# A fused state-space and attention block: the next image's statistics and the next scan's inputs loaded at other places

**Profiler page.** How to read it: one execution, slowest core, us unless ns; L and a number is a source line. 1 busy time by engine, 2 the same in 40 slices (tenths; PEclk the granted TensorE clock), 3 DMA queues, 4 the chain that set the end, 5 groups by cost and what they waited for, 6 DMA issues and landing times.

```text
span 10590.9 us, 176490 instructions
## 1 busy us (share of the span) xinstructions
PE 7876.2 (74%) x54832; PEld 2567.1 (24%) x54832; DVE 7511.7 (71%) x6473; ACT 6471.5 (61%) x11834; POOL 6348.9 (60%) x4464
## 2 busy tenths in 40 slices
PE   4576568887688866887688876888768874888658
PEld 1122222222222222222222222222222221222212
DVE  0788658885688946887488956888568875888530
ACT  2343238784577836876477845777357762777468
POOL 0677637783587835876277844777357763777320
PEclk7565579897798977988788987999878885899679
DMA  2555525653356525655156533565245551565200
GB/s 60 162 181 193 160 65 186 192 183 99 121 185 189 181 62 161 193 182 171 52 182 187 190 119 103 185 191 183 70 148 186 183 181 35 184 189 177 86 26 19
DMA packets 768716, 1537.21 MB, mean 145 GB/s; under 512 B 85528, under 2 KB 412996, under 8 KB 758800
## 3 DMA queue, kind: packets, MB, share of 16 engines
q1 hardware_dynamic: 767760, 1525.52, 46.3%
HBM read 1272.74 MB, written 252.44 MB: 144 GB/s over the span
## 4 chain that ended last, share of the span: by engine, by line
PE 34%; issue 19%; DVE 14%; ACT 10%; DMA 10%; POOL 6%; SPq 6%; ACTq 0%; DVEq 0%; POOLq 0%
PE ps L1720 6%; PE ps L1652 5%; PE ps L1586 4%; DMA job_u<-u_scratch 4%; PE ps L1640 4%; DVE rings L1345 4%; ACT probs_buf L1131 4%; DVE job_buf L1345 3%; DVE ps L1324 3%; POOL hc_buf L904 2%; DMA rep<-xd_scratch 2%; PE ps L1627 2%; PE ps L1811 2%; PE ps L1810 2%; PE ps L1669 1%
## 5 line engine op out<-in xcount | busy, mean ns | idle before, releaser
L1131 ACT ACTIVATE probs_buf<-ps 128x384 f32<-128x384 f32 x6912 | 3150.4, 491 | 1172.0 <-PE ps L1720 1105.9
L904 POOL TENSOR_TENSOR hc_buf<-rings,rep 128x768 f32<-128x768 f32 x1152 | 2094.8, 1818 | 1376.5 <-DVE rings L1345 1361.0
L1324 DVE TENSOR_TENSOR ps<-ps,rep 128x768 f32<-128x768 f32 x2304 | 2175.5, 944 | 762.5 <-PE ps L1628 624.0
L1720 PE MATMUL ps<-qp_buf,kp_buf 108*128 108x384 bf16 x6912 | 2281.6, 351 | 563.6 <-ACT probs_buf L1131 281.8
L904 POOL TENSOR_TENSOR hc_buf<-job_buf,rep 128x768 f32<-128x768 f32 x1152 | 2094.9, 1819 | 989.5 <-DVE job_buf L1345 985.2
L1652 PE MATMUL ps<-probs_buf,v_buf 128*13 128x384 f32 x13824 | 1589.0, 534 | 111.6 <-DVE att_buf L1363 79.2
L1640 PE MATMUL ps<-hc_buf,sum_states 128*32 128x144 f32 x24576 | 1492.0, 330 | 136.7 <-POOL hc_buf L904 136.7
L1627 PE MATMUL ps<-st_buf,pick_channel 96*128 96x512 bf16 x2304 | 1009.1, 438 | 697.9 <-DMA st_buf<-part_scratch 332.8
L1345 DVE TENSOR_TENSOR_SCAN job_buf<-rings,ps 128x768 f32<-128x768 f32 x768 | 1368.4, 1782 | 103.3 <-ACT rings L1118 59.0
L1720 PEld LDWEIGHTS ps<-qp_buf,kp_buf 108*128 108x128 bf16 x6912 | 649.9, 97 | 3044.1 <-ACT probs_buf L1131 2145.1
L1118 ACT ACTIVATE st_buf<-st_buf,a_cols 128x768 f32<-128x768 f32 x1152 | 1063.5, 927 | 339.1 <-DMA st_buf<-delta_scratch 338.9
(11 more groups left out here) (188 smaller groups left out, 8213.8 us busy)
## 6 DMA issues: line engine op xcount, KB each, us to landing
st_buf<-delta_scratch SPq DMA_DIRECT2D x1152, 384.0 KB
rings<-delta_scratch SPq DMA_DIRECT2D x1152, 384.0 KB
part_scratch<-job_buf SPq DMA_DIRECT2D x1152, 72.0 KB, 3.3
st_buf<-part_scratch SPq DMA_DIRECT2D x192, 432.0 KB, 7.1
rep<-xd_scratch SPq DMA_DIRECT2D x192, 384.0 KB
job_u<-u_scratch SPq DMA_DIRECT2D x192, 192.0 KB
delta_scratch<-job_buf SPq DMA_DIRECT2D x192, 192.0 KB, 4.8
qp_buf<-qk_scratch SPq DMA_DIRECT2D x864, 36.0 KB
```

The source lines that it names most:

```text
L904: pool.tensor_tensor(hc[tile % 2][:, chunk(kk, v)], h_ring[t % 2], rep_third(1, kk, v), ALU.mult).then_inc(s["hc_ready"], 1)
L1131: act.activation(probs[(m % 2) * HG + h], bank(slots["score", p]), ACT.Exp, scale=SCALE)\
L1324: dve.tensor_tensor(u_slot(t), u_slot(t), rep_third(0, kk, t % SPT), ALU.mult)\
L1720: pe.matmul(bank(slots["score", p]), k_parts[:, h, m * 128:(m + 1) * 128], q_ring[:, (kk * NS + q) % 2, h, :], start=True, stop=True).then ...
```

**Old kernel.**

| | us |
|---|---|
| median of 3 runs | 10566.79 (10554.76 to 10604.52) |
| profiled execution | 10593.03, span 10590.9 |
| PE busy | 7876.2 (74%) |
| DVE busy | 7511.7 (71%) |
| ACT busy | 6471.5 (61%) |
| POOL busy | 6348.9 (60%) |
| DMA, mean over the span | 145 GB/s |

**Task.**

```python
# layer 0 on gn(x), L = 2304, 192 inner channels, K = 4 directions, N = 16 states
xx, z = split(in_proj @ x)
xx = gelu(depthwise_conv3x3(xx) + b)
xs = [rows, columns, rows reversed, columns reversed] of xx
dts, B, C = split(x_proj[k] @ xs[k])
delta = softplus(dt_w[k] @ dts + dt_b[k])
h = h * exp(delta * A) + (delta * u) * B;  y = sum_n h * C + u * D   # for each position
out = out_proj @ (layernorm(sum of the four y) * gelu(z));  x = x + out
# layer 1 on gn(x)
q, k, v = depthwise_conv3x3(w_qkv @ x);  q, k normalized for each head (8 heads of 12)
x = x + w_proj @ (softmax(q k^T * scale) v)
```

**Change tried.** Five things are moved. (1) The next front's image is loaded ahead of the last direction, VectorE takes its statistics in the scan's last steps, TensorE and ScalarE their parts among the last of the attention, VectorE (GpSimd before) normalizes, and store and first chunk stand ahead of the loads of y; the output of the batch before is stored behind y's and u's loads; y's sum waits for y alone, u has a semaphore of its own. (2) The next scan's parts and five deltas are loaded inside "back", once the buffers are free, B's rows as soon as the keys are split, C's rows once v is transposed. (3) Keys are split ahead of queries, and each part is stored as soon as it is there. (4) The first queries and keys are loaded in steps 1 to 10 of the first stretch. (5) The odd projections alternate two banks and three stages, two for each norm, and v's transposes use five banks.

```diff
+SPLIT = (1, 0)
...
+FIRST_KEYS = (3, 7, 10)
...
-        half = [hc_buf[:, :].bitcast(BF16), y_acc[:, :].bitcast(BF16)]
+        half = [y_acc[:, :].bitcast(BF16), hc_buf[:, :].bitcast(BF16)]
...
+        odd_stage = [y_acc[:, L + i * PC:L + (i + 1) * PC] for i in range(3)]
...
+                    if ab is not None and i == 0:
+                        if t == 1:
+                            parts_stored(ab)
+                            load_queries(0, 0, 5)
+                        if t == 2:
+                            load_queries(0, 5, 9)
+                        if t in FIRST_KEYS:
+                            load_keys(0, FIRST_KEYS.index(t))
...
+            def store_part(b, o, r):
+
+                t = SPLIT[o]
+                sp.wait_ge(s[("a_s1", "a_s2", "a_s3")[r]], b * 2 + o + 1)
+                apart(sp)
+                sp.dma_start(qk_dram[t, :, r], parts[t][r]).then_inc(s[("q_stored", "k_stored")[t]], 16)
...
+            def enter(b):
+                if isinstance(b, int) and b == 0:
+                    for i in range(SPT):
+                        load_rep(b, 0, i)
+                    for n in range(LEAD):
+                        first_deltas(b * K, 0, n)
+                    first_parts(b)
+                    return
+                for o, r in ((0, 0), (1, 0), (0, 1), (1, 1)):
+                    store_part(b - 1, o, r)
+                sp.wait_ge(s["a_s3"], (b - 1) * 2 + 1)
+                apart(sp)
+                load_rep(b, 0, 0, (0,))
+                store_part(b - 1, 0, 2)
+                for i in range(1, SPT):
+                    load_rep(b, 0, i, (0,))
+                store_part(b - 1, 1, 2)
+                sp.wait_ge(s["v_tr"], b * 5)
+                apart(sp)
+                for i in range(SPT):
+                    load_rep(b, 0, i, (1,))
...
+            def before_enter(b, fb):
+
+                sp.wait_ge(s["tap_mult"], b * 18)
+                apart(sp)
+                first_parts(b)
+                for n in range(LEAD):
+                    if n == 3:
+                        if fb is not None:
+                            for i in range(4):
+                                store_odd(fb, i)
+                        sp.wait_ge(s["n_ss"], b * NORMS)
+                        apart(sp)
+                    first_deltas(b * K, 0, n)
+                if fb is not None:
+                    for i in (4, 5):
+                        store_odd(fb, i)
+
+            def directions(b, ab, more, fb):
                 for kk in range(K):
                     kidx = b * K + kk
                     if kk + 1 == K and more:
                         front_stored(b + 1)
+                        if fb is not None:
+                            front_step(fb, 0, 0)
...
-                if ab is not None:
-                    store_out(ab)
...
+                    front_step(fb, 0, 19)
+                sp.wait_ge(s["y_stored"], (b + 1) * (2 * NS * 256))
+                apart(sp)
+                if fb is not None:
+                    first_chunk(fb)
+                sp.dma_start(y[0], y_dram[0, 0:DA, :]).then_inc(s["y_loaded"], 16)
+                sp.dma_start(yt[0], y_dram[1, 0:DA, :]).then_inc(s["y_loaded"], 16)
+                for hf in range(2):
+                    p = slice(64 * hf, 64 * hf + 64)
+                    sp.dma_start(y[1][p, :], y_dram[0, DA:DI, hf * HL:(hf + 1) * HL]).then_inc(s["y_loaded"], 16)
...
+                sp.dma_start(u[0], of_batch(u_dram, b)[0, 0, 0:DA, :]).then_inc(s["u_loaded"], 16)
...
+                if not (isinstance(b, int) and b == 0):
+                    store_out(b - 1)
+                sp.dma_start(xres[:, :], a["x"][bass.ds(b, 1), :, :].rearrange("b c l -> (b c) l"))\
+                  .then_inc(s["xr_loaded"], 16)
+                if fb is not None:
                     front_chunks(fb)
+                if not (isinstance(b, int) and b == NB - 1):
+                    before_enter(b + 1, fb)
...
+                    if t == PROJ_EV and fb is not None:
+                        front_step(fb, 0, 14)
+                    if ab is not None:
+                        leftover((ab + 1) * STRETCHES, t, 0, 1)
...
-                        act.activation(nsq[n % 2], qkv[n // 2][:, (n % 2) * HL:(n % 2 + 1) * HL], ACT.Square)\
+                        act.activation(nsq[n % 2], qkv[SPLIT[n // 2]][:, (n % 2) * HL:(n % 2 + 1) * HL], ACT.Square)\
...
-                        project_out(fb, CHUNKS + n - 1)
-
-                if fb is not None:
-                    for i in range(3, CHUNKS):
-                        project_out(fb, CHUNKS + i)
+                        for i in (2 * n - 2, 2 * n - 1):
+                            project_out(fb, CHUNKS + i)
...
+            def front_norm(fb):
+
+                dve.wait_ge(s["f_std"], (fb + 1) * 2)
+                apart(dve)
+                dve.tensor_scalar(xs, xs, f_gn[:, 0:1], f_gn[:, 4:5], ALU.subtract, ALU.mult)\
+                   .then_inc(s["f_norm"], 1)
+
+            def front_sums(fb):
+
+                for t in range(3, 7):
+                    front_step(fb, 0, t)
...
+                    if kk + 1 == K and fb is not None:
+                        front_sums(fb)
                     for T in (2 * TG - 2, 2 * TG - 1):
                         y_evacuate(kidx, NS - 1, T, kk % 2)
                 if ab is not None:
                     leftover((ab + 1) * STRETCHES, COPY_O)
+                if fb is not None:
+                    front_step(fb, 0, 10)
...
-                    for t in range(BODY):
-                        front_step(fb, 0, t)
-                dve.wait_ge(s["y_loaded"], 144 * (b + 1))
+                    front_norm(fb)
+                dve.wait_ge(s["y_loaded"], 96 * (b + 1))
...
+                dve.wait_ge(s["u_loaded"], 48 * (b + 1))
...
+                for o, t in enumerate(SPLIT):
+                    dve.wait_ge(s["a_s1"], b * 2 + o + 1)
...
+                    values(o)
+                for o, t in enumerate(SPLIT):
+                    dve.wait_ge(s["a_r1"], b * 2 + o + 1)
+                    dve.wait_ge(s["a_s2"], b * 2 + o + 1)
+                    if o == 1 and fb is not None:
+                        for sem_o in f_xo:
+                            dve.wait_ge(sem_o, odd_count(fb) + 32)
...
+                for j in (2, 3, 4):
+                    values(j)
...
+                if fb is not None:
+                    front_step(fb, 0, 9)
+                if ab is not None:
+                    denominators(f, 0)
+                if fb is not None:
+                    front_step(fb, 0, 13)
+                if ab is not None:
+                    project(1, f, 1)
...
+                if not (isinstance(b, int) and b == 0):
+                    pe.wait_ge(s["pj_ev"], b * STRETCHES)
...
-                        ins = pe.transpose(ps[:, 5 - j % 2, col:col + C], qkv[2][:, m * 128:(m + 1) * 128],
+                        ins = pe.transpose(ps[:, 5 - j, col:col + C], qkv[2][:, m * 128:(m + 1) * 128],
```

More of the change, by code:

```diff
@@ L264, in build @@
         st_loaded = [sem(f"st_loaded{i}") for i in range(2)]
-        rep_loaded = [sem(f"rep_loaded{i}") for i in range(SPT)]
+        rep_loaded = [[sem(f"{n}_rows_loaded{i}") for i in range(SPT)] for n in ("b", "c")]
+        f_xo = [sem(f"f_xo{i}") for i in range(3)]
         ks_loaded = [sem(f"ks_loaded{i}") for i in range(SPT)]
@@ L386, in u_slot, with even_count, odd_count, norms_done @@
             return flat[:, U0 + t % 2 * 1024 + lo:U0 + t % 2 * 1024 + hi]
+        odd_stage = [y_acc[:, L + i * PC:L + (i + 1) * PC] for i in range(3)]
+        def even_count(fb):
+            if isinstance(fb, int) and fb < 2:
+                return 6 * fb
+            return fb * 6 + 6
+        def odd_count(fb):
+            if isinstance(fb, int) and fb == 0:
+                return 0
+            return fb * 32 - 32
+        def norms_done(fb):
+            if isinstance(fb, int) and fb < 2:
+                return 3 * fb + 1
+            return fb + 3
+        def stat_bank(fb):
+            return 1 if isinstance(fb, int) and fb == 1 else 2
         def front_bank(fb):
@@ L411, in batches @@
             enter(0)
-            directions(0, None, True)
+            directions(0, None, True, 2)
             back(0, 2)
@@ L464, in first_deltas, with load_rep @@
                 load_delta(kidx, kk, n)
-            def load_rep(b, kk, i):
+            def load_rep(b, kk, i, js=(0, 1)):
                 k = KS_ORDER[kk]
                 cc = SPT - 1 - i if k >= 2 else i
-                for j in range(2):
+                for j in js:
                     r = BC_ROWS[k] + N * j
@@ L597, in front_chunks @@
                 load_chunk(fb, 0)
+            def front_chunks(fb):
                 for c in range(CHUNKS):
@@ L602, in front_chunks, with store_odd @@
                     front_step(fb, c + 1, 23)
-                for f in (CHUNKS + 1, CHUNKS + 2):
-                    for t in range(BODY):
-                        front_step(fb, f, t)
```

(78 more changed lines are left out.)

97 lines of the change are left out of this document (46 added, 51 removed).

**Predicted.** It took two bare stretches per batch, the seams into the back part and into the scan, to carry the change: 10566.8 - 144 - 231 + 21 = 10212. It predicted 10213 us, range 10090 to 10350.

**Outcome.** Run time went down by 2.8%.

| | before | after |
|---|---|---|
| median, us | 10580.78 (10554.76 to 10604.52, 4 runs) | 10289.92 (10263.27 to 10294.99, 4 runs) |
| ratio | | 0.9721, 95% interval 0.9689 to 0.9752 |
| profiled execution's span | 10590.9 | 10285.2 |

The account below looks back on a forecast made before the run.

Parts of the forecast that it names:

- Queries, keys, deltas and parts leave the gap ahead of the scan: Seam from last splits into the scan: only C's rows still needed, near 5272, against VectorE's 5304.95; 33 us, seven times, 231 us.
- The front starts 33 us earlier: Seam into the back part: with x loaded and its statistics taken under the scan, first matmul near 4980, not 5013.40.
- The second chunk gains 20 us of them: Seam into the back part: its load, behind 7.7 MB at 232 GB/s, lands near 5011, 20 us before 5031.50.
- 24 us of it reach the end: Seam into the back part: 24 us gained in each of six batches that have a front behind them, 144 us.
- The first stretch gives back 3 us each: Scan's first stretch: eighteen more issues stand between the first deltas, costing 3 us each time, 21 us.
- The strongest way to end slower: Head starts are lost, and queries' and keys' issues with their landing starve the scan's first stretch, 7 x 27 us: 10755 us.

**Why the prediction was right, and which of its sizes were off.**

The forecast was 10213 us, a gain of 354 us, with a range of 10090 to 10350; measured was 10289.92 us, a gain of 291 us. The main cause of the measured gain is that the next scan's five deltas and two tiles of parts were loaded inside the back part and not behind the last split. With these loads put back alone, the kernel took 10425.84 us against 10289.92 us, 136 us more, nearly half of the gain, and the time from the last split to the scan's first multiply was 34.9 us and not 8.8. Before the change it was 44.7 us.

- *Queries, keys, deltas and parts leave the gap ahead of the scan: 33 us each time, seven times, 231 us.* The size was right, the gap fell by 35.9 us, 251 us in all, and deltas and parts made 26.1 us of it. The other 9.8 us came with the order of splits, stores and rows, by which SyncE reaches the parts' place 8.9 us sooner. That queries and keys were part of it was wrong: before the change TensorE waited 41.0 us for the parts, issued at 5286.47, and the queries followed only at 5289.08; and with their loads put back ahead of the first stretch the gap stayed at 8.5 us. I had taken C's rows as what remains in it. They do not hold the first multiply, but the fourth, which comes 6.7 us behind the third and not 2.8. What remains is 5 us where the loop over the batches does not turn and 10.5 to 12.8 us where it does, and the profile names no releaser for the latter.
- *The front starts 33 us earlier.* Right: the first front matmul came 25.3 us behind the scan's last multiply and not 57.7, 32.4 us.
- *The second chunk gains 20 us of them.* The size was right, 21.5 us (75.8 to 54.3), and the cause half right. I had its load wait in the queue for 7.7 MB at 232 GB/s. But it was not in the queue yet, for a wait in SyncE's program: the output's store, put behind y's and u's loads, took 18.43 us to land where it had taken 4.6, and the second chunk's load is issued only then. With that load issued ahead of the store the second chunk came 45.6 us behind the last multiply and not 54.3, and the kernel took 10218.01 us, 72 us less by the medians, of which the passages of the trace show 56. The bytes do count too: the load then needed 16.21 us. The Trainium skill, "DMA: Bandwidth & Descriptors", section "Two DMAs through the same engine are not ordered", says that within one queue of one DMA engine descriptors start in order; the traces agree, with 2.27 us for a chunk's load ahead of y's and 16.21 us for one behind.
- *24 us of it reach the end, in six batches, 144 us.* Somewhat too much. The centering came 16.4 us earlier and the last split 18.4 us earlier, 110 us in all. The order on the queue is the smaller part: with y's and u's loads ahead of the front's store and first chunk again, the store took 21.0 us against 7.4, but the centering came only 5.9 us later, and the kernel took 20 us more, 10309.91 us. The other 10.5 us stayed with the early x, its statistics under the scan, VectorE's normalization (1.66 us, where GpSimd took 8.75 us), the output's store behind y's loads and a sum of y that no longer waits for u. These were not run apart, and which of them carries it stays open.
- *The first stretch gives back 3 us each, 21 us.* This is the term that was mis-sized. The first stretch gave back 8.6 us, 60 us in seven scans. The other eleven took 3.5 us more in this trace, which makes 85 us in all; but in five variants that leave them alone they took from 0.8 us less to 1.8 us more than before the change, so the 25 us are not shown to be its doing. The tenth stretch, in which the next front's x is now loaded, is longer in all six kernels, by 1.8 to 3.1 us. I had priced the eighteen issues of queries and keys as SyncE's time. What costs is that the scan starts while the stores of the splits and the rows of B and C are still in the queue, so a load takes some 12 us from issue to landing (11.8 us for the keys), and an engine that works in its program's order stops for each that comes late: VectorE for GpSimd at C's rows, TensorE for the keys. Before, the same landings lay in the gap. With queries and keys loaded ahead of the first stretch again, the scan started just as early and its first stretch was 87.7 us, since the wait moved to the next direction's job load, 12.3 us. With the first keys ahead of the queries it moved to the queries and the job loads, with 84.4 us. So the give-back is not the keys' place, but the work that SyncE and the queue still owe. Loads that left this place altogether shortened gap and stretch together: 119.2 us before, 91.9 us after, and 113.2 us with deltas and parts put back alone, which is 149 of the 191 us that the seven scans gained there.
- *Not in the sum:* 19 us behind the last scan, 6 us in the seventh batch's passage and 3 us ahead of the first back part, 28 us, which made up for part of the 85 us.

The strongest way to end slower, starved first steps worth 27 us in each scan with no head start kept, had its mechanism right and its size wrong: both waits exist (8.6 us in a scan's first stretch and 10.9 us ahead of the second chunk) but are smaller than the head starts that they follow (35.9 and 32.4 us).

**What to carry to other kernels.**

Idle time between two stages that one queue feeds is best cut by loads that move to a stretch where the queue is nearly empty, in this case the convolution of the back part (a DMA share of 0.10 before the change, from 5100 to 5250 us), and by those loads first for which the critical engine waits; moving a load from just ahead of this stage to just inside of it only changed who waits. A store whose landing the issuing engine waits for belongs behind the loads that the critical engine needs next: here one such wait, for a landing of 18.4 us ahead of TensorE's next chunk, cost 56 us in six passages, some 12 of them by the clock, which the changed kernel could have had besides its 291. And a head start is to be priced by the end of the first stretch behind it, not by its first instruction.

**What the runs showed of the hardware beside this.**

The same instructions in the same program order run at different clocks from one passage to the next. Two passages of the kernel after, from the first gate projection to the last output projection (windows, as above; the sixth number behind the stretch is the granted clock):

```profile
3733.00:3762.00 29.00, 19.62 (x49) 5.95 (x48) 24.53 (x52) 9.27 (x16) 2.18 (x1) 0.91 0.00 1
4924.00:4967.00 43.00, 37.57 (x52) 10.26 (x52) 24.82 (x52) 10.83 (x19) 2.18 (x1) 0.50 0.00 1
```

In the second the clock is at 1.2 GHz throughout, in the first mostly at 2.4 GHz; a pair of matmuls (L1970) takes 1.65 us there and 0.91 us here. The matmuls of the 12 us ahead of it took 0.91 us a pair in both passages, with the same waits, and nothing in those rows tells the two apart. The Trainium skill, "TensorE: Matmul & The Clock Gate", section "Part 1: The HAM clock gate", says that the clock gate had only these two settings in three measured kernels; the durations agree. It makes some 10 us for a passage: from the centering to the second group norm's output it is 51.3 us where the clock held (one passage of six in the kernel after, two of six with the second chunk's load ahead) and 60.6 to 63.1 us where it fell, as in all six before. In the changed kernel and its five variants the clock held in five of 36 passages. No run here shows what decides it.
